# A transformer block's projection stage: another order for its first token tile

## The edit

Tile 0 gets its own order on TensorE (`first_tile`): the high-by-high passes of both query pairs run block by block as the high parts of `h` come, then the passes with the low query weights and the low parts of `h`, then the key pairs, half of tile 1's turns, the first block of values, the other half of the turns, and the other values. ScalarE splits tile 0 between the query weights and the key weights. VectorE takes the low part of the key weights from GpSimd, and the low part of the value weights moves behind two rotations and tile 1's layernorm; the layernorm is cut into `statistics` and `normalise`. Tile 1's modulation and split come behind all four rotations of tile 0. The loops begin at their second round, with tile 1 written ahead of them.

```diff
--- before.py
+++ after.py
@@ -332,6 +332,10 @@
             nc.vector.memset(c_act[:, :, B:], 0.0).then_inc(padded, 1)
 
             def layernorm(i, u):
+                statistics(i, u)
+                normalise(i, u)
+
+            def statistics(i, u):
                 t = i * 2 + u
                 dve.wait_ge(x_in[u], (i + 1) * DMA)
                 for s in range(SUB):
@@ -340,6 +344,9 @@
                 dve.sem_inc(stats_seen, 1)
                 for s in range(SUB):
                     nc.vector.bn_aggr(mv[:, s], st[:, s]).then_inc(aggr, 1)
+
+            def normalise(i, u):
+                t = i * 2 + u
                 dve.wait_ge(rstd_done, t + 1)
                 for s in range(SUB):
                     nc.vector.tensor_scalar(xn[:, s], xt[u][:, s], mv[:, s, 0:1], rstd[:, s:s + 1],
@@ -413,9 +420,21 @@
             dve.wait_ge(mod_read, 2)
             modulated(0, 0, range(KT))
             split(0, 0, range(KT))
+            weight_lo(dve, nc.vector, 1)
+            dve.wait_ge(const_in, 2 * DMA)
+            rope(0, 0, 0)
+            statistics(0, 1)
+            rope(0, 0, 1)
+            normalise(0, 1)
             weight_lo(dve, nc.vector, 2)
-            dve.wait_ge(const_in, 2 * DMA)
-            with dve.Fori(0, NT // 2 - 1) as i:
+            rope(0, 0, 2)
+            rope(0, 0, 3)
+            modulated(0, 1, (0, 1))
+            split(0, 1, (0, 1))
+            modulated(0, 1, (2, 3))
+            split(0, 1, (2, 3))
+            tile(0, 1)
+            with dve.Fori(1, NT // 2 - 1) as i:
                 for u in range(2):
                     tile(i, u)
             tile(NT // 2 - 1, 0, late=True)
@@ -460,8 +479,7 @@
                     r_split(i, u, n)
 
             rstds(0, 0)
-            for m in range(2):
-                weight_lo(pool, nc.gpsimd, m)
+            weight_lo(pool, nc.gpsimd, 0)
             with pool.Fori(0, NT // 2 - 1) as i:
                 for u in range(2):
                     tile(i, u, False)
@@ -533,10 +551,10 @@
             act.wait_ge(c_loaded, DMA)
             nc.scalar.activation(c_act[:, :, 0:B], c_in[:], ACT.Silu).then_inc(silu_done, 1)
             rows(0)
-            for m in range(2):
+            weight_hi(0)
+            split(0, 0, range(KT))
+            for m in range(1, 3):
                 weight_hi(m)
-            split(0, 0, range(KT))
-            weight_hi(2)
             act.wait_ge(mask_loaded, DMA)
             nc.scalar.activation(top.mask_r[:], mask_in[:], ACT.Copy).then_inc(top.const_done, 1)
             act.wait_ge(ident_in, DMA)
@@ -603,6 +621,37 @@
                 for s in range(SUB):
                     value(i, u, s)
 
+            def first_tile():
+                pe.wait_ge(w_hi_done, 1)
+                for k in range(KT):
+                    pe.wait_ge(h_hi_done, k + 1)
+                    for n in range(2):
+                        for a in range(2):
+                            cols = (n * 2 + a) * P
+                            nc.tensor.matmul(pair[n][:, a], w[0][0][:, k, cols:cols + P], h[0][0][:, k],
+                                             start=(k == 0), stop=False)
+                pe.wait_ge(w_lo_done[0], 1)
+                for n in range(2):
+                    for ws, hs in ((1, 0), (0, 1)):
+                        for k in range(KT):
+                            if n == 0 and hs == 1:
+                                pe.wait_ge(h_lo_done, CR_HLO + k + 1)
+                            for a in range(2):
+                                cols = (n * 2 + a) * P
+                                last = nc.tensor.matmul(pair[n][:, a], w[0][ws][:, k, cols:cols + P], h[0][hs][:, k],
+                                                        start=False, stop=(hs == 1 and k == KT - 1))
+                    last.then_inc(pair_done, 1)
+                pe.wait_ge(w_lo_done[1], 1)
+                for n in range(2, 4):
+                    rotary_pair(0, 0, n)
+                turn(0, 1, (0, 1))
+                pe.wait_ge(w_lo_done[2], 1)
+                pe.wait_ge(mod_read, 2)
+                value(0, 0, 0)
+                turn(0, 1, (2, 3))
+                for s in range(1, SUB):
+                    value(0, 0, s)
+
             def last_tile(i, u):
 
                 units = iter(range(len(top.UNITS)))
@@ -651,7 +700,9 @@
             pe.wait_ge(ident_in, DMA)
             columns(0)
             turn(0, 0, range(KT))
-            with pe.Fori(0, NT // 2 - 1) as i:
+            first_tile()
+            tile(0, 1)
+            with pe.Fori(1, NT // 2 - 1) as i:
                 for u in range(2):
                     tile(i, u)
             pe.wait_ge(v_out_done, (NT - 2) * SUB + CR_V)
```

## The computation

```python
x = L0_attn_x                                   # (4, 1024, 512), float32
mod = (silu(L0_c) @ L0_wmod).reshape(4, 6, 1, -1)
sa, ca, ga, sb, cb, gb = (mod[:, n] for n in range(6))
ga = (2 * (ga >= 0) - 1) * maximum(abs(ga), 0.25)    # gb likewise
h = layernorm(x) * (1 + ca) + sa
q, k, v = h @ Wq.T, h @ Wk.T, h @ Wv.T          # 512 -> 512 each, 16 heads of 32
q, k = rope(q), rope(k)
x = x + ga * (causal_attention(q, k, v) @ Wo.T)
h = layernorm(x) * (1 + cb) + sb
x = x + gb * ((silu(h @ Wg.T) * (h @ Wu.T)) @ Wd.T)  # 512 -> 2 x 2048 -> 512
```

## Where the time went without the edit

| | |
|---|---|
| median of 3 runs | 2113.46 us (2108.69 to 2115.07) |
| the profiled execution | 2107.71 us, span 2106.0 us |
| TensorE matmul busy in the span | 2003.4 us (95%) |
| VectorE, ScalarE, GpSimd busy | 58%, 45%, 50% |
| TensorE busy in 0 to 120 us | 98.86 us |
| TensorE's longest wait there | 10.0 us, for VectorE's `h0l` (L360) |
| four products of one pair by VectorE, L367 to L370 | 0.68 us each |
| the two products combined by GpSimd, L445 and L446 | 1.29 us each |
| a pair rounded by ScalarE, L493 | 1.06 us |

### One profiled run, no edit

The page is one execution under the profiler, slowest core; times in us unless marked ns, Lnnn a source line. Parts: engine busy times, 40 slices in busy tenths (PEclk is TensorE's granted clock), DMA queues, the critical chain, the costliest instruction groups (busy, mean ns, idle before and its releaser), DMA issues. The chain is left out here.

```text
span 2106.0 us, 31843 instructions
## 1 busy us (share of the span) xinstructions
PE 2003.4 (95%) x10676; PEld 1468.7 (70%) x10676; DVE 1222.9 (58%) x1906; ACT 954.2 (45%) x1770; POOL 1053.4 (50%) x769
## 2 busy tenths in 40 slices
PE   5999985899999999999987999999999999999998
PEld 4888864455555555554775888888888888888886
DVE  6676653677777677774653546444554455455522
ACT  2222212455555556557354454445543554444522
POOL 4665532234434334435675455654466445664524
PEclk8999997999999999999998999999999999999999
DMA  7545559877787688621673211422124221422113
GB/s 282 195 174 193 151 155 171 142 107 116 98 113 115 85 113 121 94 97 51 223 287 139 76 51 56 135 80 66 59 68 126 86 60 51 126 84 75 41 41 109
DMA packets 178887, 242.80 MB, mean 115 GB/s; under 512 B 10256, under 2 KB 101680, under 8 KB 177712
## 3 DMA queue, kind: packets, MB, share of 16 engines
q1 hardware_dynamic: 172304, 231.37, 45.4%
q10 hardware_dynamic: 6432, 9.47, 1.4%
HBM read 164.77 MB, written 75.51 MB: 114 GB/s over the span
## 5 line engine op out<-in xcount | busy, mean ns | idle before, releaser
L1048 ACT ACTIVATE attend_probs<-attend_trans 128x512 f32<-128x512 f32 (+3 forms) x768 | 336.2, 492 | 280.0 <-PE attend_trans L891 277.2
L131 DVE TENSOR_REDUCE top_maxima<-attend_score 128x1 f32<-128x384 f32 (+3 forms) x330 | 196.7, 632 | 102.9 <-PE attend_score L122 102.7
L1090 POOL TENSOR_SCALAR_AFFINE_SELECT attend_probs<-attend_probs 128x512 f32<-128x512 f32 x128 | 81.2, 634 | 290.6 <-ACT attend_probs L1048 290.6
L131 DVE TENSOR_REDUCE top_first<-attend_score 128x1 f32<-128x512 f32 x240 | 155.3, 684 | 34.4 <-PE attend_score L116 33.9
L907 PE MATMUL attend_acc<-attend_probs,attend_vs 128*32 128x512 f32 (+3 forms) x1536 | 164.9, 501 | 1.1 <-POOL attend_probs L1090 0.7
L1595 PE MATMUL mlp_banks<-feed_rows_h,feed_w1h 128*128 128x512 f32 x448 | 138.7, 391 | 4.4 <-POOL feed_w1l L1500 2.8
L1500 POOL TENSOR_TENSOR feed_w1l<-mlp_sums,feed_w1h 128x768 fp32r<-128x768 f32 (+1 forms) x62 | 81.4, 1313 | 121.4 <-ACT feed_w1h L1494 121.4
L1500 POOL TENSOR_TENSOR feed_w0l<-mlp_sums,feed_w0h 128x768 fp32r<-128x768 f32 (+1 forms) x62 | 80.0, 1290 | 123.1 <-ACT feed_w0h L1494 123.1
L1595 PE MATMUL mlp_banks<-feed_rows_h,feed_w0h 128*128 128x512 f32 x448 | 138.7, 391 | 2.6 <-ACT mlp_hidden L1604 1.7
L1595 PE MATMUL mlp_banks<-feed_rows_l,feed_w0h 128*128 128x512 f32 x448 | 138.4, 390 | 0.0
L1595 PE MATMUL mlp_banks<-feed_rows_l,feed_w1h 128*128 128x512 f32 x448 | 138.4, 390 | 0.0
(11 more groups left out here) (227 smaller groups left out, 4985.1 us busy)
## 6 DMA issues: line engine op xcount, KB each, us to landing
feed_raw<-w_guT SPq DMA_DIRECT2D x62, 512.0 KB, 4.5
mlp_wd_raw<-w_downT SPq DMA_DIRECT2D x64, 256.0 KB, 2.8
project_xt<-x SPq DMA_DIRECT2D x8, 1024.0 KB, 5.9
q_hi<-project_r_hi SPq DMA_DIRECT2D x16, 512.0 KB, 2.8
q_lo<-project_r_lo SPq DMA_DIRECT2D x16, 512.0 KB, 3.7
k_hi<-project_r_hi SPq DMA_DIRECT2D x16, 512.0 KB, 2.8
k_lo<-project_r_lo SPq DMA_DIRECT2D x16, 512.0 KB, 3.8
v<-top_v_out SPq DMA_DIRECT2D x32, 256.0 KB, 3.9
```

What stands on the lines that cost most here:

```text
L131: self.nc.vector.reduce_max(to, scored, AX.X).then_inc(self.unit_read, 1)
L1048: nc.scalar.activation(probs[s % BUFS][:, i, off:], trans[:, (s * HG + i) % RING, off:], ACT.Exp, scale=SCALE).then_inc(exp_done, 1)
L1090: nc.gpsimd.affine_select(block_, block_, [[0, HG], [1, P]], ALU.is_ge, 0.0, base=0, channel_multiplier=-1).then_inc(masked, 1)
```

## Expected

TensorE was taken to bound the opening: up to 14 us of idle time and slow clock would go, most given back in tile 0's values, leaving 4 us gained and later work shifted; forecast 2109.5 us, range 2102 to 2115.5.

## Timing with the edit

The kernel needs nearly the same time, 0.36% more.

| | before | after |
|---|---|---|
| median of 20 runs each | 2114.53 us (2102.46 to 2121.05) | 2119.32 us (2110.53 to 2127.94) |
| ratio after to before, 95% interval | | 1.0036 (1.0019 to 1.0053), about 7.6 us |
| profiled execution's span | 2106.0 us | 2123.1 us |
| first products of tile 1 | 65.70 us | 64.41 us |
| first products of attention | 357.34 us | 355.41 us |

The 7.6 us are the ratio times the median of before; the two medians lie 4.8 us apart. The two spans differ by 17.1 us, more than the change costs: the profiled execution of before (2107.71 us) lies 6.8 us under its median, that of after (2124.84 us) 5.5 us over its own. So the two traces alone can't be subtracted; what is the change's own must recur in other executions.

What follows compares the result with a forecast made beforehand.

Steps and rivals of the forecast that it cites:

- idle time and low clock at the start: Opening, TensorE: about 10 us idle plus 2 us to 3 us of slow clock would go, up to 14 us.
- given back in the values of tile 0: Tile 0's values: TensorE would wait about 5 us for a value bank and 2 us before the turns' second half.
- Tile 1 would start at 61.4 us: End of the opening: TensorE would start tile 1 near 61.4 us instead of 65.70.
- the sum: Opening up to tile 1: the gain less what the chain of tile 0's values gives back, 4 us gained.
- the way to end slower: Opening: clock falls in both waits, chain 5 us longer, tile 1 2 us later, slots add 2: 2117.5 us; slower 0.05.
- The later work would shift with it: Everything after tile 1's start: it would shift with the 4 us gained in the opening.

## Afterwards

### Why the prediction was wrong

The main cause of the outcome: the change writes the first round of the projection's loops out, which moves all of TensorE's later code by 650 instructions. TensorE's code is fetched in blocks of 256 instructions (packets of 16,384 bytes in the traces). The attention loop now starts late in such a block, and at its one jump back TensorE waits twice for code instead of once. Attention works through 16 head groups, and the one at the jump takes 52.1 us on average in the five profiles with the loop at the new place, and 44.1 us in the three with it at the old one; an undisturbed one takes 39.2 us. Of these 8.0 us, 5.7 are the waits, and 2.3 are products at the lower clock behind them. Writing the loops out alone, with the old opening, made the kernel 1.0036 times as long, the same as the whole change. Moving the loop's start alone by 138 filler instructions made the kernel before 1.0068 times as long, and 118 of them in the changed kernel, which put its loop at the old place in a block again, brought its ratio from 1.0036 to 1.0006.

Point by point:

- The prediction's idle time and low clock at the start would go. Right: the first products came at 18.47 us, predicted 18.7, and the granted clock was 1.00 where it had been 0.51 and 0.62.
- Most of it would be given back in the values of tile 0, by ScalarE's queue and the two value banks. Right in mechanism: TensorE waited 4.4 us there (predicted 5) and 3.3 us ahead of the turns (predicted 2).
- Tile 1 would start at 61.4 us. Mis-sized: it started at 64.41, and at 65.39 in a second execution. The bank was free 1.4 us later than summed (57.25, not 55.8), and the last two value blocks took 7.2 us instead of the 5.6 in the sum, since the granted clock fell again in these waits (0.73 in 45 to 50 us, 0.84 in 50 to 60). The gain at tile 1 was 0.3 to 1.3 us and not 4. That the clock could fall there was only in the way to end slower; it fell in all three executions with this opening and no filler (0.72 to 0.89 in 45 to 50 us, 0.67 to 0.84 in 50 to 60).
- The later work would shift with it. This is the step that failed, and it changed the sign: the sum had no term for what the longer code does later. The opening's lead did arrive: attention started 1.4 to 1.9 us earlier in two executions of the changed kernel. Then the jump back in attention took 8.0 us more. A lead of nearly 2 us less 8.0 us gives 6 us slower, and 7.6 was measured, with an interval of 4.0 to 11.2.
- The way to end slower was a longer chain in the opening, at 2117.5 us. The chain was longer, and still no loss by itself: tile 1 started earlier, not later. With the loop's place put back by filler the changed kernel took 1.0006 times as long as the kernel before (0.9990 to 1.0022), and in it the filler itself delayed attention by 3.2 us. So the new order of the opening may be worth about 2 us; that is worked out, not measured by itself, and the interval leaves it open.

Why was it not seen? The diff was read for its order and not for its length. It shows the added `tile(0, 1)` and `Fori(1, ...)`, and the profile before has a wait of 3.1 us without a releaser at 693.5 us: a sign that TensorE waits for its code there. The section "Instruction fetch mechanics" of the Trainium skill's "Runtime: NRT & Kernel Launch" says that a taken branch to code that isn't held stalls the engine until the fetch is done; the traces agree for the first wait (2.5 to 3.8 us in all eight, ending 1.8 to 2.0 us after a block of code had landed). That a start late in its block brings a second wait is what the filler showed here, put into one kernel and taken back by it in the other.

Open: how the first interval of attention differs between executions. VectorE writes the low part of some maxima once in a head group. In the eight profiles the time from the first such write to the third was 90.4 to 102.0 us; it was 90.4 in the profiled execution of before and 102.0 in that of the changed kernel, and these 11.6 us are most of why the spans differ by 17.1. The loads there ran at 181 GB/s in one trace and 122 in the other. With the loads of head group 3 issued later in both kernels it was 99.5 and 99.4 us, so nothing points to the change, but no run isolates it. Only two places of the loop were tried, so where between them the second wait sets in is open. Open too is why the next block's fetch began only 4.6 to 8.4 us after the first had landed; the DMA engines were full with loads then, and no run took these away.

### What to carry to other kernels

When a change writes out a round of a loop or adds instructions anywhere ahead of a long loop, count the instructions: compare the place of each later loop's start, not only the order of the work. Run the added code alone (old order, new length) as a control before any credit or blame goes to the order. And look for waits without a releaser at jumps back in the profile before; where one stands, a few hundred instructions upstream can be worth more than the stage that is being tuned.

### What the runs showed of the hardware

- One jump back on TensorE to a loop of 2,645 instructions cost 4.9 us over an undisturbed interval when the loop started at instruction 39 of a block of 256, and 12.9 us at 177, counted in the compiled stream (44.1 and 52.1 less 39.2). The second wait, 3.3 to 6.8 us, came after the same 14 products in all five traces.
- The fetches of the code stand in the traces, as packets of 16,384 bytes on a DMA queue of kind `instruction`. TensorE went on 1.5 to 2.0 us after the block it lacked had landed, at all thirteen waits.
- A wait costs more than its length: after two waits of 10.0 us together the granted clock stayed at 0.50 for some 20 us, and the 283 products of the interval kept TensorE busy for 47.2 us in place of 39.2.
- A wait instruction on TensorE that is already met is not free: the kernel with 138 of them made its first product at 16.63 us and the one with 118 at 14.49 us, so about 0.11 us each, an estimate from this one difference.
- The medians of one and the same kernel moved little between calls (2113.04 to 2114.53 us for the kernel before), while its single runs spread from 2099.94 to 2121.05 us. A single pair of profiles can show more than twice the true difference, as here (17.1 against 7.6 us).
